# Last sum of a mixture-of-experts layer: all expert results loaded up front into two regions that weights had, instead of a three-buffer loop

## What was changed

The three buffers and the loops go. The first choices are loaded to `early`, the region of the first expert weights, and the second choices to `q_w2`, the region of the second, each with room for all 25 tiles. SP issues all 14 loads with no wait between them, the 53-row tile first, then pieces of 4, 4, 4, 4, 4, 2 and 2 tiles. DVE sums the 53-row tile first, then takes tiles in pairs: the first operation of both tiles, then the second of both. ACT stores each piece when it is summed. All addresses are constants.

```diff
@@ -1415,62 +1415,51 @@
             step(i)
 
 
-    NC, BUFS = 4, 3
-    ROUNDS = (NT - 1) // (NC * BUFS)
-    assert (NT - 1) % (NC * BUFS) == 0
-    y_in = work[:, 0:BUFS * 2 * NC * D].rearrange("p (b k j d) -> p b k j d", b=BUFS, k=2, j=NC)
-    y_last = spare[:, 0:2 * D].rearrange("p (k d) -> p k d", k=2)
-    for n in ("comb", "o_ready", "last_loaded"):
+    PIECES = [4, 4, 4, 4, 4, 2, 2]
+    assert sum(PIECES) == NT - 1
+    piece_at = [sum(PIECES[:n]) for n in range(len(PIECES))]
+    y_of = [early[:, 0:NT * D].rearrange("p (t d) -> p t d", d=D), q_w2[:, 0:NT * D].rearrange("p (t d) -> p t d", d=D)]
+    for n in ("comb", "o_ready", "last_loaded", "o_stored"):
         S[n] = sem(n)
-    y_got = [sem(f"y_got{b}") for b in range(BUFS)]
-    o_stored = [sem(f"o_stored{b}") for b in range(BUFS)]
+    y_got = [sem(f"y_got{n}") for n in range(len(PIECES))]
 
 
     def sp_combine(sp):
-        def load(i, b):
-            for k in range(2):
-                sp.dma_start(y_in[:, b, k, :, :], results[ds(i * (BUFS * NC * P) + (k * NP + b * NC * P), NC * P), :].rearrange("(j p) d -> p j d", p=P)).then_inc(y_got[b], 16)
-
         for b in range(2):
             sp.wait_ge(y_stored[b], 16 * STEPS)
-        for b in range(BUFS):
-            load(0, b)
-        with sp.Fori(1, ROUNDS) as i:
-            for b in range(BUFS):
-                sp.wait_ge(o_stored[b], i * 16)
-                sp.sem_inc(S["sp_past"], 1)
-                load(i, b)
-        sp.dma_start(y_last[0:LAST, :, :], results[0:2 * NP, :].rearrange("(k n) d -> n k d", k=2)[(NT - 1) * P:N, :, :]).then_inc(S["last_loaded"], 16)
-        sp.wait_ge(S["last_loaded"], 16)
+        for k in range(2):
+            sp.dma_start(y_of[k][0:LAST, NT - 1, :], results[k * NP + (NT - 1) * P:k * NP + N, :]).then_inc(S["last_loaded"], 16)
+        for n, (lo, tiles) in enumerate(zip(piece_at, PIECES)):
+            for k in range(2):
+                sp.dma_start(y_of[k][:, lo:lo + tiles, :], results[k * NP + lo * P:k * NP + (lo + tiles) * P, :].rearrange("(j p) d -> p j d", p=P)).then_inc(y_got[n], 16)
 
     def dve_combine(dve):
-        def combine(n, y0, y1, res, w, wait):
-
-            dve.scalar_tensor_tensor(out=y0, in0=y0, scalar=w[0], in1=res, op0=ALU.mult, op1=ALU.add).then_inc(S["comb"], 1)
-            dve.wait_ge(S["comb"], wait)
-            dve.sem_inc(S["dve_past"], 1)
-            dve.scalar_tensor_tensor(out=y0, in0=y1, scalar=w[1], in1=y0, op0=ALU.mult, op1=ALU.add).then_inc(S["o_ready"], 1)
-
-        with dve.Fori(0, ROUNDS) as i:
-            for b in range(BUFS):
-                dve.wait_ge(y_got[b], i * 32 + 32)
-                for j in range(NC):
-                    t = i * (BUFS * NC) + (b * NC + j)
-                    combine(P, y_in[:, b, 0, j, :], y_in[:, b, 1, j, :], xres[:, ds(t, 1), :].rearrange("p a d -> p (a d)"),
-                            [wts[:, k, ds(t, 1)] for k in range(2)], t + 1)
-        dve.wait_ge(S["last_loaded"], 16)
-        combine(LAST, y_last[0:LAST, 0, :], y_last[0:LAST, 1, :], xres[0:LAST, NT - 1, :], [wts[0:LAST, k, NT - 1:NT] for k in range(2)], NT)
+        done = [0]
+
+        def combine(tiles, n):
+            for t in tiles:
+                y0 = y_of[0][0:n, t, :]
+                dve.scalar_tensor_tensor(out=y0, in0=y0, scalar=wts[0:n, 0, t:t + 1], in1=xres[0:n, t, :], op0=ALU.mult, op1=ALU.add).then_inc(S["comb"], 1)
+            for t in tiles:
+                done[0] += 1
+                y0 = y_of[0][0:n, t, :]
+                dve.wait_ge(S["comb"], done[0])
+                dve.scalar_tensor_tensor(out=y0, in0=y_of[1][0:n, t, :], scalar=wts[0:n, 1, t:t + 1], in1=y0, op0=ALU.mult, op1=ALU.add).then_inc(S["o_ready"], 1)
+
+        dve.wait_ge(S["last_loaded"], 32)
+        combine([NT - 1], LAST)
+        for n, (lo, tiles) in enumerate(zip(piece_at, PIECES)):
+            dve.wait_ge(y_got[n], 32)
+            for t in range(lo, lo + tiles, 2):
+                combine([t, t + 1], P)
 
     def act_combine(act):
-        with act.Fori(0, ROUNDS) as i:
-            for b in range(BUFS):
-                act.wait_ge(S["o_ready"], i * (BUFS * NC) + (b + 1) * NC)
-                act.sem_inc(S["act_past"], 1)
-                act.dma_start(out[ds(i * (BUFS * NC * P) + b * NC * P, NC * P), :].rearrange("(j p) d -> p j d", p=P), y_in[:, b, 0, :, :]).then_inc(o_stored[b], 16)
-        act.wait_ge(S["o_ready"], NT)
-        act.dma_start(out[(NT - 1) * P:N, :], y_last[0:LAST, 0, :]).then_inc(o_stored[0], 16)
-        for b in range(BUFS):
-            act.wait_ge(o_stored[b], 16 * (ROUNDS + (b == 0)))
+        act.wait_ge(S["o_ready"], 1)
+        act.dma_start(out[(NT - 1) * P:N, :], y_of[0][0:LAST, NT - 1, :]).then_inc(S["o_stored"], 16)
+        for lo, tiles in zip(piece_at, PIECES):
+            act.wait_ge(S["o_ready"], 1 + lo + tiles)
+            act.dma_start(out[lo * P:(lo + tiles) * P, :].rearrange("(j p) d -> p j d", p=P), y_of[0][:, lo:lo + tiles, :]).then_inc(S["o_stored"], 16)
+        act.wait_ge(S["o_stored"], 16 * (len(PIECES) + 1))
 
     with nc.Block() as block:
```

## The program it belongs to

```python
x = x + gnn(layernorm(x)) + mix(layernorm(x))
# experts: each row goes to the 2 of 8 with the highest gate probability
cw = zeros((N, E)).at[rows, top2_idx].add(top2_vals)
for e in range(8):
    h = gelu(layernorm(x) @ W1[e] + b1[e])
    acc += cw[:, e] * (h @ W2[e] + b2[e])
return x + acc
```

## Baseline

| what | value |
|---|---|
| measured, median of 3 runs | 853.88 us |
| profiled execution, its own time | 851.86 us |
| its span | 850.0 us |
| PE busy | 730.0 us (86%) |
| DVE busy | 544.4 us (64%) |
| HBM read / written over the span | 85.21 MB / 17.09 MB |
| first load of the last sum issued | 807.64 us from the start of the span |
| loads of the last sum | 12 of 512.0 KB, median 5.8 us from issue to landing |
| stores of the last sum | 6 of 512.0 KB, median 4.3 us |

### One profiled run, no edit

The page is one execution under the profiler, slowest core; times in us unless marked ns, Lnnn a source line. Parts: engine busy times, 40 slices in busy tenths (PEclk is TensorE's granted clock), DMA queues, the critical chain, the costliest instruction groups (busy, mean ns, idle before and its releaser), DMA issues.

```text
span 850.0 us, 14772 instructions
## 1 busy us (share of the span) xinstructions
PE 730.0 (86%) x5098; PEld 677.5 (80%) x5098; DVE 544.4 (64%) x1407; ACT 250.2 (29%) x685; POOL 505.5 (59%) x533
## 2 busy tenths in 40 slices
PE   2679999889999999999999999706899999999700
PEld 2579999878999999999999999605688888888600
DVE  6746666635756767667566563399677777777454
ACT  2701111111233333333333232532333333333200
POOL 1177777777777777777777777501455555555200
PEclk9589999959999999999999999755899999999955
DMA  8574444533334334354343366420222222223185
GB/s 247 184 232 127 134 124 131 116 104 105 112 114 118 112 114 117 113 162 118 117 115 109 110 216 200 156 98 0 63 75 75 76 75 76 76 75 76 38 258 194
DMA packets 62987, 103.29 MB, mean 122 GB/s; under 512 B 15177, under 2 KB 43806, under 8 KB 62787
## 3 DMA queue, kind: packets, MB, share of 16 engines
q0 software_dynamic: 24192, 66.09, 26.7%
q1 hardware_dynamic: 35153, 32.45, 12.1%
q10 hardware_dynamic: 3570, 3.80, 1.3%
HBM read 85.21 MB, written 17.09 MB: 120 GB/s over the span
## 4 chain that ended last, share of the span: by engine, by line
PE 44%; POOL 29%; issue 11%; DVE 7%; DMA 6%; ACT 1%; ACTq 0%; DVEq 0%; SPq 0%; POOLq 0%
POOL e_w L416 28%; PE bank L1268 15%; PE bank L429 7%; PE bank L542 5%; PE bank L1325 3%; PE bank L1332 3%; PE bank L531 2%; PE bank L448 2%; PE bank L1346 1%; DMA spare<-expert_results 1%; PE bank L564 1%; DMA aggT<-xn_rows,from_row 1%; DMA e_w<-xn_rows,c_src 1%; PE bank L454 1%; PE bank L575 1%
## 5 line engine op out<-in xcount | busy, mean ns | idle before, releaser
L416 POOL DMA_INDIRECT e_w<-xn_rows,c_src x392 | 378.6, 966 | 151.9 <-issue 116.4
L429 PEld LDWEIGHTS bank<-spare,e_w 128*128 128x128 f32 x1568 | 194.2, 198 | 18.5 <-issue 14.5
L429 PE MATMUL bank<-spare,e_w 128*128 128x64 f32 x1568 | 193.4, 279 | 13.3 <-DMA e_w<-xn_rows,c_src 12.8
L1289 POOL DMA_INDIRECT aggT<-xn_rows,from_row x56 | 58.5, 1044 | 113.5 <-PE bank L1346 57.3
L614 DVE TENSOR_TENSOR aggT<-aggT,bank 128x128 f32 x98 | 27.8, 283 | 113.2 <-PE bank L429 72.7
L1268 PE MATMUL bank<-xT_parts,aggT_parts 128*128 x224 | 84.4, 388 | 2.2 <-DVE aggT_parts L1384 2.2
L1365 ACT ACTIVATE aggT<-bank,e_b 128x128 f32<-128x128 f32 x224 | 60.8, 383 | 85.2 <-PE bank L1332 85.2
L1295 POOL DMA_INDIRECT expert_results<-aggT,to_row x56 | 55.5, 990 | 34.2 <-DVE aggT L1395 26.1
L1268 PE MATMUL bank<-mix_w_parts,aggT_parts 128*128 x224 | 74.1, 341 | 0.0
L1382 DVE CAST aggT_parts<-aggT 128x256 fp32r<-128x256 f32 (+1 forms) x112 | 39.5, 353 | 37.8 <-ACT aggT L1365 31.9
L542 PE MATMUL bank<-xT,mix_w 128*128 128x128 f32 x400 | 61.7, 277 | 0.0
(11 more groups left out here) (223 smaller groups left out, 1347.0 us busy)
## 6 DMA issues: line engine op xcount, KB each, us to landing
e_w<-xn_rows,c_src POOLq DMA_INDIRECT x392, 2.8
aggT<-expert_results SPq DMA_DIRECT2D x12, 512.0 KB, 5.8
q_w<-in_L_ffn_W SPq DMA_DIRECT2D x4, 1024.0 KB, 6.2
e_w<-in_L_ffn_W SPq DMA_DIRECT2D x4, 1024.0 KB, 5.9
xn_rows<-e_w SPq DMA_DIRECT2D x5, 640.0 KB, 3.4
q_w<-xn_rows SPq DMA_DIRECT2D x25, 128.0 KB, 2.5
xn_rows<-q_w SPq DMA_DIRECT2D x25, 128.0 KB, 1.8
out<-aggT ACTq DMA_DIRECT2D x6, 512.0 KB, 4.3
```

The costliest lines, as they stand in the source:

```text
L416: pool.indirect_dma_start(out=ring[c % RING], out_offset=None, in_=xn_rows[:, :], in_offset=bass.IndirectOffsetOnAxis(ap=c_src[:, c:c + 1] ...
L429: ins = pe.matmul(win(g)[:, m * WIN:(m + 1) * WIN], ring[s][:, m * P:(m + 1) * P], onehot[:, g % HOTS, j, :], start=(j == 0 and m == 0), s ...
L1289: pool.indirect_dma_start(out=xg[:, b, :], out_offset=None, in_=xn2_rows[:, :], in_offset=bass.IndirectOffsetOnAxis(ap=from_row[:, 2 * i + ...
```

## Measured

The edit saved 1.0% of the run time.

The changed kernel takes 845.70 us (844.72 to 847.21), the kernel before 854.52 us beside it; the ratio is 0.9896 (95% interval 0.9882 to 0.991). The profiled execution has a span of 842.8 us against 850.0.

A forecast was written before the change was run, and what follows sets the result against it. The prediction took DMA to bound the changed last sum: last piece in at 836.7 us, 1.6 for its two tiles, 5.6 for the end, about 843.9, taken as 843.3. That is 6.7 us less: 847.2 us measured, range 843.8 to 850.2.

The forecast's parts named there:

- DVE's pace: DVE on the last sum's 24 full tiles: 0.8 us a tile in pairs instead of 1.12, 19 us in all.
- the second's wait for the first: Between a tile's two DVE operations: dependent start 0.72 us after the first, where operations that don't wait start 0.40 apart.
- DMA becomes the limit: Last sum: DVE asks for more than DMA gives; all but the last stores, 9.3 MB, take 26.5 us at about 350 GB/s.
- the feared fall to 230 GB/s side by side: Last sum: 6.5 MB after the first 3 MB at 230 GB/s, kernel about 857 us; chance of slower by over 0.2% 0.04.
- the last piece of two tiles: End of the last sum's loads: lands at 836.7 us, 2.2 us of latency included; its two tiles take 1.6 us.
- The step that failed: Last sum's 53 rows: no separate cost at the front; 5.6 us from the last store's issue to the end.
- 5.6 us from the last store's issue to the end: End of the span: 5.35 us before; 5.6 taken because the last store is 256 KB instead of 53 KB.
- the 843.9 to which the prediction's terms came: End of the span in us; taken as 843.3 because loads running ahead of stores would make it a little earlier.
- the 350 that were taken: DMA rate in the last sum: about 350 GB/s, as the busy slices of the kernel before show.
- 6.45: Last sum's loads: MB that DMA moves in, beside 3.2 MB out.
- loads in at 847 us: Slow case at 230 GB/s: last load lands near 847, kernel takes about 857 us; chance of slower by over 0.2% 0.04.

## Looking back

### Why the prediction was right, and where its sum was off

**The main cause.** The kernel got faster by 8.8 us, of which the two traces show 7.2, because DVE's stretch on the 24 full tiles went from 30.1 to 22.8 us, and the end behind it from 6.5 to 2.6 us; 3.9 us were given back at the start of the sum, where the first full tile is summed 9.6 us after the first load's issue instead of 5.7 (−7.3 − 3.9 + 3.9 = −7.3 us, 850.0 to 842.8 within rounding). Of the stretch of full tiles, 5.4 us come with loads that wait for no store and code without a loop: with the loop's semaphore increment kept and one tile at a time the new arrangement took 24.75 us instead of 30.13. Of these 5.4 us 2.94 are DVE's waits for reloads, which are gone, and about 2.2 are 0.09 us less in each of 24 tiles. Taking the increment out gave another 1.1 us, pairs of tiles the last 0.8. These parts overlap: pairs alone, in the old loop, shortened the stretch by 5.9 us, but then DVE waited 7.7 us instead of 2.9 for reloads and for the last 53 rows, and that kernel was only 0.3% faster than before. The end is shorter because the last 53 rows are no longer summed there (1.2 us) and the last store is a quicker one.

**DVE's pace was predicted right, its reason only in part.** The prediction gave 0.8 us a tile instead of 1.12; 0.79 was measured. It laid the 0.72 us between a tile's two operations to the second's wait for the first. With pairs undone and nothing else the two start 0.52 us apart, and with the increment put back as well 0.63: the data's own wait is 0.12 us over the 0.40 of independent operations, and 0.20 us was the loop's bookkeeping between wait and operation. Pairs hide both: in the old loop, with its bookkeeping left in, they too took 0.79 us a tile. Code without a loop would have brought 0.20 of the 0.33 us by itself.

**That DMA becomes the limit was right in most of the sum, but not at its end.** Loads and stores together ran without a gap at 315 to 385 GB/s until 832 us, so the feared fall to 230 GB/s side by side did not come. The prediction had the last piece of two tiles land at 836.7 us and set the end. It landed at 837.3, but DVE came to it only at 838.55: the last load that DVE waited for was that of the fifth of seven pieces, at 833.8 us, and from there eight tiles, not two, were still to sum, 6.4 us until 840.2.

**The step that failed is the short tile.** The prediction gave it no cost at the front and took 5.6 us from the last store's issue to the end, from the 5.35 that the old kernel's last store showed. Both were wrong: the first full tile was summed 3.9 us later than before, and the end took 2.6 us. In the old kernel that store of 53 rows moved at 20 to 27 GB/s, where the 128-row store in front of it moved at about 350, about 1/16 of it: one of the 16 DMA engines. In the changed kernel the two loads of 53 rows, 106 KB, went first, and each piece behind them had a share on that engine: the first piece was summed 8.9 us after its own first issue instead of 5.7. An estimate from the sizes fits: between the landing of the 53 rows (814.65) and that of the first piece (817.39) an engine has 1/16 of two loads of 512 KB to bring, 66 KB, which in 2.74 us is 24 GB/s. The delay lasted to the end: at 832.9 us the full rate ended, what was left of the loads came at 23 to 26 GB/s where no store ran, and the last one landed at 837.3, 4.4 us later, about what 106 KB take at that rate. With these rows moved as 48 and 5 the first piece was summed 5.6 us after its first issue, the last sum was 4.3 us shorter than in the changed kernel, and the kernel took 0.9858 of the time before instead of 0.9896. With the same split in the old kernel the stretch from the last store's issue to the end fell from 5.35 to 3.16 us. With the short tile put last in the changed kernel the delay went to the end: DVE waited 4.4 us for it, and the kernel was 0.38% slower than the changed one. The Trainium skill's page "DMA: Bandwidth & Descriptors", section "Why a DMA increments its semaphore by 16 and not by 1", states that a transfer is split over the largest number of engines up to 16 that divides its slowest dimension on both sides; 53 is prime, which leaves one. The runs agree with that rule: 20 to 27 GB/s for 53 rows, and the delay gone with 48 and 5.

**So the total was right by errors that cancel.** The predicted end of the span was 843.3 us, the measured 842.8. The last load was in 0.6 us later than predicted (837.3, not 836.7), DVE had 1.3 us more to do behind it (2.9, not 1.6), and the end from the last sum took 2.6 us, 3.0 less than the 5.6 taken for it, since the last store was of 128 partitions: 0.6 + 1.3 − 3.0 = −1.1 us against the 843.9 to which the prediction's terms came before rounding it down by 0.6. That the last load came so near its forecast, 29.5 us after the first issue where 29.1 were predicted, was luck as well: traffic of 360 to 385 GB/s was faster than the 350 that were taken, and the one engine's delay gave that back. With the rows moved as 48 and 5 it landed after 26.4 us. Two slips in the sums matter little: the loads are 6.40 MB, not 6.45, and loads in at 847 us make 858 us by the prediction's own terms, not 857.

**What stays open.** The two profiled executions took 851.86 and 844.72 us, 7.1 apart, which the 7.2 of the traces cover; the medians are 8.8 apart. The executions of one kernel differ by 2 us and more, and the point at which the last sum begins lies at 806.7 to 813.4 us in the eight profiled ones, ahead of all that was changed. What moves it no run shows.

### What to carry to other kernels

Before loading everything at once, look at what stands first in the queue. A ragged tile of 53 rows moved here on one DMA engine, and every transfer behind it waited for its share on that engine until the last load; moved as a multiple of 16 rows and the remainder, the same rows held no load up. When a dependent pair of short operations is slow in a hardware loop, look at what the loop puts between wait and operation as well as at the data: here that was 0.20 of 0.72 us, and taking tiles in pairs hid it together with the wait for data. And price two remedies for one stretch together, not one by one: pairs alone shortened it by 5.9 us, and the new loads without loop or pairs, but with the loop's increment, by 5.4; all of it together by 7.3.

### What the runs showed of the hardware that was not expected

- A transfer of 53 rows moves at 20 to 27 GB/s, and one of 128 at about 350. At the head of the queue, 106 KB of it made the second 512 KB load of the first piece land 3.4 us later (8.5 us from its issue instead of 5.1) and left the loads on one engine 4.4 us behind at their end.
- On DVE one semaphore increment between a wait and the operation that follows cost 0.11 us a tile (0.63 against 0.52 us), and what else the loop had there 0.09. With tiles in pairs neither showed: 0.79 us a tile in the loop and without it.
- Loads and stores side by side kept 360 to 385 GB/s in slices of 1.275 us, no less than loads alone (315 to 383).
- With the two 53-row loads first, SP's fourth issue took 1.78 us and the next ones about 1.3, where the first three took 0.24 to 0.39. With these rows moved as 48 and 5, none of the first eight took over 0.51 us, and 1.3 came only with the tenth. So the slow transfer holds up SP's issues too; by what means no run shows.
